# The first phase of a six-layer decoder: features in fp32 on 32-row tiles, outputs made transposed

## The diff under test

The function of the first phase is written anew, and its bodies are unrolled rather than looped. Query and key features of a tile are made together: for each of four row groups of 32, fp32 products of 32 rows go to a bank of their own, queries feature by row and keys token by row. ScalarE raises each bank (256 columns) and VectorE adds the small constant to all 1024 columns at once. Squares move from ScalarE to VectorE. The sums hold values and ones in equal widths, so outputs and their denominators come out transposed, by eight products of 32 columns each, and the division makes the transposed output directly. The value bias is folded into the output bias once. The residual enters by a product with the identity. The norm moves from VectorE to ScalarE. x is loaded once per tile, not twice.

The helper `since(eng, sem, count)` waits for the count if it is above zero.

```diff
+        p_pj, p_kv, p_o, p_y = ps(), ps(), ps(), ps()
+        p_z = [ps() for k in range(4)]
...
+            def residual(o):
+                pool.wait_ge(xl[o % 8], 16 * (o // 8 + 1))
+                since(pool, s_y, o - 1)
+                pool.tensor_tensor(xb[:, o % 2, :], x_t[:, o % 8, :], bo_all[:, :], ALU.add).then_inc(s_xb, 1)
+
+            def spread(o):
+                b = o % 2
+                pool.wait_ge(s_mv, o + 1)
+                pool.tensor_tensor(vare[:, b, :], mv[:, b, 1:2], eps[:, :], ALU.add).then_inc(s_ve, 1)
+                since(pool, s_ln, o - 1)
+                pool.tensor_tensor(neg[:, b, :], mv[:, b, 0:1], mone[:, :], ALU.mult).then_inc(s_ng, 1)
+                pool.wait_ge(s_ve, o + 1)
+                pool.tensor_tensor(rstd[:, b, :], vare[:, b, :], half[:, :], ALU.pow).then_inc(s_rs, 1)
+                pool.wait_ge(s_ng, o + 1)
+                pool.wait_ge(s_rs, o + 1)
+                pool.tensor_tensor(nmr[:, b, :], neg[:, b, :], rstd[:, b, :], ALU.mult).then_inc(s_nm, 1)
+
+            for t in STEPS:
+                if live(t - 1):
+                    residual(t - 1)
+                if live(t - 2):
+                    spread(t - 2)
 
         @block.tensor
         def _(pe):
...
-                b = t.at(1)
-                if b.there:
-                    if b.opens:
-                        pe.wait_ge(ready, 6)
-                    done(pe, s_kl, b, 2)
-                    freed(pe, s_ek, b, 1)
-                    i = b.buf(2)
-                    products(pe, p_zk[:, :], k_h[:, i, :], k_l[:, i, :], ft_h[:, :], ft_l[:, :], stop=False)
-                    pe.matmul(p_zk[:, :], ks_h[:, i, :].bitcast(F32R), nm_h[:, :].bitcast(F32R), start=False,
-                              stop=False)
-                    pe.matmul(p_zk[:, :], ks_l[:, i, :].bitcast(F32R), nm_h[:, :].bitcast(F32R), start=False,
-                              stop=True).then_inc(s_zk, 1)
-                if t.there:
-                    done(pe, s_kc, t)
-                    done(pe, s_qe, t)
-                    freed(pe, s_ot, t, 1)
-                    for g in range(G):
-                        mm = pe.matmul(p_on[:, 4 * g * VW:4 * (g + 1) * VW], eq[:, t.buf(2), g, :],
-                                       kvm[:, t.buf(2), 4 * g:4 * g + 4, :], start=True, stop=True)
-                    mm.then_inc(s_on, 1)
-                if b.there:
-                    done(pe, s_q, b, 4)
-                    freed(pe, s_eq, b, 1)
-                    for g in range(G):
-                        out = p_zq[:, g * P:(g + 1) * P]
-                        pe.matmul(out, ft[:, g * P:(g + 1) * P], qT[:, b.buf(2), :], start=True, stop=False)
-                        mm = pe.matmul(out, nm[:, g * P:(g + 1) * P], qs[:, b.buf(2), :], start=False, stop=True)
-                    mm.then_inc(s_zq, 1)
...
+            def features(z):
+                pe.wait_ge(s_q2, z + 1)
+                since(pe, s_ex, z)
+                i = z % 2
+                for part in range(4):
+                    for r in range(4):
+                        rows, cols = slice(32 * r, 32 * r + 32), slice(P * r, P * r + P)
+                        w = (ft, nm)[part % 2][rows, cols]
+                        src = (qk, qk2)[part % 2][rows, i, part // 2, :]
+                        out = p_z[r][:, P * (part // 2):P * (part // 2) + P]
+                        lhs, rhs = (w, src) if part < 2 else (src, w)
+                        mm = pe.matmul(out, lhs, rhs, start=(part % 2 == 0), stop=(part % 2 == 1), skip_group_check=True)
+                mm.then_inc(s_z, 1)
+
+            def turned(a):
+                pe.wait_ge(xl[a % 8], 16 * (a // 8 + 1))
+                since(pe, s_q, 2 * a)
+                since(pe, s_v, a)
+                pe.transpose(p_pj[:, 0:P], x_t[:, a % 8, :], idn[:, :]).then_inc(s_tr, 1)
+
+            def project(a):
+                pe.wait_ge(s_xc, a + 1)
+                x = xT[:, a % 2, :]
+                pe.matmul(p_pj[:, P:2 * P], wq_s, x, start=True, stop=True)
+                pe.matmul(p_pj[:, 2 * P:3 * P], wk_s, x, start=True, stop=True)
+                pe.matmul(p_pj[:, 3 * P:4 * P], x, wv_s, start=True, stop=True).then_inc(s_pj, 1)
+
+            def gathered(t):
+                pe.wait_ge(s_ee, t + 1)
+                pe.wait_ge(s_v, t + 1)
+                since(pe, s_kc, t)
+                for g in range(4):
+                    mm = pe.matmul(p_kv[:, 64 * g:64 * g + 64], e[:, t % 3, g, P:2 * P], va[:, t % 4, g, :, :],
+                                   start=True, stop=True)
+                mm.then_inc(s_kv, 1)
+
+            def spread_out(v):
+                pe.wait_ge(s_kc, v + 1)
+                since(pe, s_oT, v)
+                for part in range(2):
+                    for g in range(4):
+                        mm = pe.matmul(p_o[32 * g:32 * g + 32, P * part:P * part + P],
+                                       kvm[:, v % 2, g, part, :], e[:, v % 3, g, 0:P],
+                                       start=True, stop=True, skip_group_check=True)
+                mm.then_inc(s_o, 1)
+
+            def output(o):
+                pe.wait_ge(s_oT, o + 1)
+                pe.wait_ge(s_xb, o + 1)
+                since(pe, s_ln, o)
+                pe.matmul(p_y[:, 0:P], oT[:, o % 2, :], wo_s, start=True, stop=False)
+                pe.matmul(p_y[:, 0:P], idn[:, :], xb[:, o % 2, :], start=False, stop=True).then_inc(s_y, 1)
+
+            for t in STEPS:
+                if live(t + 2):
+                    turned(t + 2)
+                if t == -2:
+                    pe.wait_ge(consts, n_consts)
+                    pe.wait_ge(blank, 5)
+                    pe.wait_ge(ready, 3)
+                    pe.matmul(p_y[:, 0:P], bv_w[:, :], wo_s, start=True, stop=True).then_inc(s_bw, 1)
+                    pe.wait_ge(ready, n_ready)
+                if live(t + 1):
+                    features(t + 1)
+                if live(t - 2):
+                    output(t - 2)
+                if live(t + 2):
+                    project(t + 2)
+                if live(t):
+                    gathered(t)
+                if live(t - 1):
+                    spread_out(t - 1)
 
         @block.scalar
         def _(act):
...
+            def copy_x(a):
+                act.wait_ge(s_tr, a + 1)
+                since(act, s_pj, a - 1)
+                act.copy(xT[:, a % 2, :], p_pj[:, 0:P]).then_inc(s_xc, 1)
+
+            def copy_qk(a):
+                act.wait_ge(s_pj, a + 1)
+                since(act, s_z, a - 1)
+                for k in range(2):
+                    act.activation(qk[:, a % 2, k, :], p_pj[:, (k + 1) * P:(k + 2) * P], ACT.Identity,
+                                   bias=b_s[:, k:k + 1]).then_inc(s_q, 1)
+
+            def copy_v(a):
+                since(act, s_kv, a - 3)
+                act.copy(va[:, a % 4, :, 0, :],
+                         p_pj[:, 3 * P:4 * P].rearrange("p (g c) -> p g c", g=4)).then_inc(s_v, 1)
+
+            def raised(z):
+                act.wait_ge(s_z, z + 1)
+                since(act, s_ee, z - 1)
+                for r in range(4):
+                    ins = act.activation(ex[:, z % 2, r, :], p_z[r][:, 0:2 * P], ACT.Exp, bias=lnm[:, :])
+                ins.then_inc(s_ex, 1)
+
+            def norm(o):
+                act.wait_ge(s_nm, o + 1)
+                since(act, stored[o % 4], 16 * (o // 4))
+                act.activation(y_t[:, o % 4, :], p_y[:, 0:P], ACT.Identity, scale=rstd[:, o % 2, :],
+                               bias=nmr[:, o % 2, :]).then_inc(s_ln, 1)
+
+            for t in STEPS:
+                if live(t + 2):
+                    copy_x(t + 2)
+                if live(t - 3):
+                    norm(t - 3)
+                if live(t + 1):
+                    raised(t + 1)
+                if live(t + 2):
+                    copy_qk(t + 2)
+                    copy_v(t + 2)
 
         @block.vector
         def _(dve):
...
+            dve.tensor_copy(bv_w[:, :], b_s[:, 2:3].broadcast_to([P, P])).then_inc(ready, 1)
+            dve.tensor_scalar(ft[:, :], fn_s[:, 0, :], root, None, ALU.mult).then_inc(ready, 1)
+            dve.tensor_scalar(nm[:, :], fn_s[:, 1, :], root * root, None, ALU.mult).then_inc(ready, 1)
+            dve.wait_ge(s_bw, 1)
+            dve.tensor_tensor(bo_all[:, :], p_y[:, 0:P], bo_s[:, :], ALU.add).then_inc(ready, 1)
+
+            def squares(a):
+                dve.wait_ge(s_q, 2 * a + 2)
+                since(dve, s_z, a - 1)
+                dve.tensor_tensor(qk2[:, a % 2, :, :], qk[:, a % 2, :, :], qk[:, a % 2, :, :], ALU.mult).then_inc(s_q2, 1)
+
+            def lifted(z):
+                dve.wait_ge(s_ex, z + 1)
+                since(dve, s_o, z - 2)
+                dve.tensor_scalar(e[:, z % 3, :, :].rearrange("p g c -> p (g c)"),
+                                  ex[:, z % 2, :, :].rearrange("p g c -> p (g c)"), small, None,
+                                  ALU.add).then_inc(s_ee, 1)
+
```

(166 more changed lines are left out.)

98 lines of the change are left out of this document (removed).

## What the kernel has to compute

```python
def _apply_kernel(x, orf):
    m, d_k = orf.shape                                   # 32, 8
    proj = jnp.einsum('bhld,md->bhlm', x, orf) / d_k ** 0.25
    norm = jnp.sum(x * x, axis=-1, keepdims=True) / (2.0 * math.sqrt(d_k))
    return (jnp.exp(proj - norm) + EPS) / math.sqrt(m)
q, k, v = (split(x @ W.T + b) for W, b in ((Wq, bq), (Wk, bk), (Wv, bv)))
q_phi, k_phi = _apply_kernel(q, orf), _apply_kernel(k, orf)
kv = jnp.einsum('bhlm,bhld->bhmd', k_phi, v)             # within each tile of 128 tokens
ksum = jnp.sum(k_phi, axis=2)
out = jnp.einsum('bhlm,bhmd->bhld', q_phi, kv) / jnp.einsum('bhlm,bhm->bhl', q_phi, ksum)[..., None]
x = _layernorm(x + merge(out) @ Wo.T + bo, axis=-1)
```

## The kernel as it stood

| what | value |
|---|---|
| median of three runs | 1405.36 us |
| profiled execution, its time and its span | 1407.6 us, 1405.8 us |
| TensorE busy over the span | 1136.9 us (81%) |
| VectorE, ScalarE, GpSimd busy | 707.0, 622.8, 556.2 us |
| 100 to 150 us (first phase): TensorE, VectorE, ScalarE, GpSimd busy | 50.00, 30.93, 22.63, 10.92 us |
| 100 to 150 us: granted clock of TensorE | 1.00 |
| 200 to 220 us (first phase ends, the next starts): TensorE busy, granted clock | 6.28 us, 0.63 |
| 220 to 240 us (next phase): TensorE busy, granted clock | 16.53 us, 0.50 |

### Profiler output for the unedited kernel

How to read it: one execution, slowest core, us unless ns; L and a number is a source line. 1 busy time by engine, 2 the same in 40 slices (tenths; PEclk the granted TensorE clock), 3 DMA queues, 4 the chain that set the end, 5 groups by cost and what they waited for, 6 DMA issues and landing times. The chain is left out here.

```text
span 1405.8 us, 32005 instructions
## 1 busy us (share of the span) xinstructions
PE 1136.9 (81%) x11376; PEld 904.7 (64%) x11407; DVE 707.0 (50%) x2165; ACT 622.8 (44%) x1402; POOL 556.2 (40%) x1050
## 2 busy tenths in 40 slices
PE   7999977999937999999837878849888850699966
PEld 6999974666625888888625555536655540599952
DVE  3666653777736444445454555436777751121113
ACT  3444423677732333333217575625656630444423
POOL 0222222555542000000055666433438777466653
PEclk9999995999977999999959999968999975799988
DMA  1111101111031800000010000012311110322224
GB/s 49 35 34 34 34 27 42 38 42 39 28 96 40 290 27 22 22 23 15 15 49 9 24 24 22 14 55 84 97 32 53 44 36 23 66 53 55 45 71 137
DMA packets 92293, 68.43 MB, mean 49 GB/s; under 512 B 11946, under 2 KB 86085, under 8 KB 90660
## 3 DMA queue, kind: packets, MB, share of 16 engines
q1 hardware_dynamic: 84708, 58.77, 14.8%
q0 software_dynamic: 4864, 6.08, 1.6%
q10 hardware_dynamic: 2592, 1.86, 0.5%
HBM read 38.33 MB, written 29.84 MB: 48 GB/s over the span
## 5 line engine op out<-in xcount | busy, mean ns | idle before, releaser
L1758 POOL DMA_INDIRECT pairs<-L1f_yo,L1f_xg x88 | 87.9, 998 | 63.8 <-DVE L1f_yo L1883 39.1
L695 DVE TENSOR_REDUCE L0x_nmax<-bank 128x4 bf16<-128x512 f32 x128 | 81.5, 678 | 49.1 <-PE bank L409 49.1
L695 DVE TENSOR_REDUCE L1x_nmax<-bank 128x4 bf16<-128x512 f32 x128 | 81.8, 681 | 47.2 <-PE bank L409 47.2
L94 PE MATMUL bank<-L0f_a_high,L0f_h_high 128*128 128x512 f32 x256 | 102.7, 401 | 3.3 <-DVE L0f_a_low L87 3.2
L1503 POOL TENSOR_TENSOR L0f_vare<-L0f_mv,L0f_eps 128x4 f32<-128x4 f32 x8 | 2.2, 278 | 251.5 <-DVE L0f_mv L1647 251.5
L94 PE MATMUL bank<-L0f_a_low,L0f_h_high 128*128 128x512 f32 x256 | 101.1, 395 | 0.0
L94 PE MATMUL bank<-L0f_a_high,L0f_h_low 128*128 128x512 f32 x256 | 101.0, 395 | 0.0
L550 ACT ACTIVATE L1x_probs<-bank 128x512 f32<-128x512 f32 x128 | 73.0, 603 | 26.5 <-PE bank L393 26.5
L550 ACT ACTIVATE L0x_probs<-bank 128x512 f32<-128x512 f32 x128 | 73.1, 603 | 19.8 <-PE bank L393 19.7
L1806 PEld LDWEIGHTS bank<-L1r_w,L1f_hid 128*120 128x120 f32 x704 | 80.0, 183 | 1.0
L1806 PE MATMUL bank<-L1r_w,L1f_hid 128*120 128x128 f32 x704 | 80.6, 273 | 0.0
(11 more groups left out here) (338 smaller groups left out, 3297.8 us busy)
## 6 DMA issues: line engine op xcount, KB each, us to landing
slots<-L0f_void SPq DMA_DIRECT2D x4, 1340.6 KB, 17.8
L1f_xg<-slots SPq DMA_DIRECT2D x8, 670.3 KB, 5.8
pairs<-L0f_zero SPq DMA_DIRECT2D x4, 1024.0 KB, 19.9
L1r_w<-in_e SPq DMA_DIRECT2D x2, 2048.0 KB, 8.9
L1f_ab<-pairs SPq DMA_DIRECT2D x16, 256.0 KB, 3.8
L0a_x<-in_x SPq DMA_DIRECT2D x32, 64.0 KB, 1.8
L0a_xr<-in_x SPq DMA_DIRECT2D x32, 64.0 KB, 1.9
between<-L0a_y SPq DMA_DIRECT2D x32, 64.0 KB, 1.6
```

Of the source, the lines that this page charges most:

```text
L94: mm = pe.matmul(out, w.bitcast(F32R), x.bitcast(F32R), start=start and k == 0, stop=stop and k == 2)
L695: dve.tensor_reduce(nmax[:, m % 2, 32 * g:32 * g + 4], bank_of("rows", m, g).rearrange("p (h k) -> p h k", k=P), AX_X, ALU.max, negate=Tru ...
L1758: pool.indirect_dma_start(parts[3], bass.IndirectOffsetOnAxis(ap=at, axis=0), yo[0:TS, e % 2, t, :], None, bounds_check=TOP_K * NB * P - 1 ...
```

## On the chip

The kernel now needs 3.0% less time.

The changed kernel takes 1361.72 us (median of four runs, 1360.7 to 1367.2) against 1405.3 us before. The ratio is 0.9699, 95% interval 0.9678 to 0.972: faster by 43.6 us.

The account below looks back on a forecast made before the run. TensorE bounds the first phase at 5.89 us a tile, then a loop between engines at 4.4 us: 32 tiles save 48 us, about 3 us return, and 1405 minus 45 gives 1360 us, 8 times in 10 within 1338 to 1386.

Parts of the forecast that it names:

- TensorE sets the pace before: In the first phase's steady part TensorE sets the pace, 5.89 us a tile; what leaves it leaves the time.
- 1.2 us for features, 0.6 us for outputs: On TensorE in the first phase, row and column tiles run side by side, replacing 3.92 us of features and outputs.
- Then a loop of features, exponentials, lift, mask and squares takes 4.4 us: After the change a first-phase loop between engines sets the pace at 4.4 us, above TensorE's some 4.0 us.
- The exponentials: Loop term of the first phase: four exponentials of 256 columns per tile, put at about 1.4 us.
- the four handovers: Loop term of the first phase: four handovers in the loop between engines, each put at under 0.1 us.
- 48 us, of which 3 us come back at the ends: 32 first-phase tiles times 5.89 minus 4.4 us gives 48 us; folded bias and deeper pipeline return about 3 us.
- The way to the other side: TensorE waits about a tenth of each tile, its clock halves, 4.0 us become 8.0, kernel about 1472 us; slower 0.09.

## Review

### Why the prediction was right

**The main cause.** TensorE was the pace of the first phase, and the change cuts its work there: from 5.89 us a tile to some 3.65 us (by estimate, 4.26 us less three gaps of 0.2 us before its weight loads). A tile took 5.89 us before and takes 4.26 us after, since a loop through ScalarE and VectorE is longer than what TensorE has left. What makes the new products cheap is that four of 32 rows run side by side: with the same products on all 128 rows, zero blocks included, a tile took 6.9 us and the kernel 1448.3 us, 86.6 us above the changed kernel and slower than before the change. The Trainium skill's page TensorEngine Tiling (Array Packing) says under Key Properties that different tiles can execute weight loads and matmuls in parallel. The traces agree: sixteen feature products of 32 rows start in four parts 0.22 to 0.33 us apart, those of 128 rows in four parts 0.9 us apart. The other parts of the rebuild (outputs made transposed, the norm on ScalarE, the unrolled bodies, one load of x) were not undone one by one, so what each of them is worth stays open.

**"TensorE sets the pace before": right.** With four products of 0.22 us per tile taken out of the kernel before, and nothing else changed, the first phase ended 23.6 us earlier and the kernel took 1381.9 instead of 1406.1 us. Of 0.89 us per tile, 0.74 us came through. At some 5.06 us per tile the old arrangement was close to its next bound: the output product then started 0.06 us after VectorE's copy of its input, instead of 0.95 us. So it seems that less work on TensorE alone would not have reached 4.26 us; no run shows it.

**"1.2 us for features, 0.6 us for outputs": right.** The prediction read both from tiles of the second phase; measured, the features take 1.2 us and the outputs 0.65 us.

**"Then a loop of features, exponentials, lift, mask and squares takes 4.4 us": right as to the loop, 0.14 us too long.** By starts in the trace: features to exponentials 1.25, exponentials to lift 1.60, lift to mask 0.61, mask to squares 0.34, squares to features 0.47, together 4.27 us. The exponentials were put too short at 1.4 us; the lift (VectorE's addition of the small constant, put at 0.7 us) and the four handovers (put at up to 0.1 us each) were put too long. The mask (VectorE's product that keeps each head's own block) and the squares were put at 0.4 us each without a row, and take 0.42 and 0.41 us. With the reciprocal cut from 0.95 to 0.25 us the tile stayed at 4.26 us, so this loop is that long by itself.

**The loop is not alone, which the prediction didn't see.** With the lift cut to one column and GpSimd's residual (its addition of the folded bias to x) left out, the tile is 4.26 us too: there the loop from the squares through reciprocal, division, output product, projections, sums and mask holds it. The reciprocal of 128 columns, 0.95 us, had no term in the prediction. With lift and reciprocal both cut, TensorE's list from the features to the sums, with mask and squares, gives 4.42 us, by estimate some 4.17 us with squares of normal length. Three bounds thus lie within some 0.1 us, and cutting one gains next to nothing: with the lift alone cut a tile took 4.51 us, since GpSimd's residual then holds up the squares, and the kernel 1366.7 us; with the reciprocal alone cut 4.26 us and 1359.0 us.

**"48 us, of which 3 us come back at the ends": right in size, and partly by luck.** From the first to the 32nd tile's features it took 182.3 us before (13.19 to 195.46) and 134.3 us after (13.66 to 148.00), 47.9 us less. The first features start 0.5 us later, and from the 32nd to the start of the second phase it takes 18.1 instead of 15.7 us. So 45.0 us remain; the medians differ by 43.6 us. But the 48 us came from a tile of 4.4 us. With the measured 4.26 us, 32 tiles give 52 us; most of what took it back to 47.9 us is that there are only 31 distances between 32 features (1.6 us) and that the first two of them are still 5.0 and 5.6 us long after the change (2.1 us more than two tiles). The prediction had no term for either, and its loop, put 0.14 us too long, made up for both. The rows for this, of the kernel before and of the changed one:

```profile
13.19 0.77 PE L94 MATMUL bank<-L0a_ft_high,L0a_k_high 128*128 128x512 f32 x1
...
195.46 0.48 PE L94 MATMUL bank<-L0a_ft_high,L0a_k_high 128*128 128x512 f32 x1
...
211.14 2.66 POOL L291 MEMSET L0x_va<- 128x3072 f32 x1 [3.12 <-POOLq L125]
```

```profile
13.66 0.81 PE L1188 MATMUL bank<-L0a_qk,L0a_feat 32*128 32x128 f32 x8
...
148.00 0.50 PE L1188 MATMUL bank<-L0a_qk,L0a_feat 32*128 32x128 f32 x8 [0.28 <-DVE L0a_qk L1316]
...
166.11 2.66 POOL L291 MEMSET L0x_va<- 128x3072 f32 x1 [3.20 <-POOLq L125]
```

**The way to the other side didn't come.** The prediction named it as TensorE waiting a tenth of each tile, its clock granted at half for that, and the kernel at 1472 us. TensorE's weight loads do stand still for some 0.6 us of each tile, in three pieces of 0.2 us, two of them behind VectorE and one without a releaser in the rows; its products still cover 49.33 of the 50 us from 100 to 150 us. The clock is granted at 1.00 from 50 to 150 us, the upper of its two levels: pieces of this length did not bring it down.

### What to carry to other kernels

When an engine is the pace, price the next loop before believing in its whole gain: add up starts, not lengths, along every chain that comes back to the same instruction, the one through the slow reciprocal as well. Weights that are zero outside 32-row blocks are worth splitting into row tiles with a bank each: here that was 2.6 us per tile between 6.9 and 4.26 us. When a balanced loop is cut, look at which operations of VectorE and GpSimd now fall on the same time.

### What was not expected of the hardware

Some operations of VectorE and GpSimd hold each other up. Between the squares and the residual the one that starts later pays. The squares (two inputs, 256 columns) take 416 ns alone and 658 ns when they start 0.08 us after GpSimd's residual. With the reciprocal cut, the order is the reverse: the squares start first and keep 416 ns, and the residual takes 659 instead of 456 ns. Beside the reciprocal, which reads a bank, the residual keeps its 456 ns (in the changed kernel it starts at 101.08, the reciprocal at 100.98). GpSimd's power operation on a single column takes 1063 ns in the changed kernel, where it starts 0.04 us after VectorE's lift, and 551 ns where the lift is cut to one column. It pays when it starts first as well: 783 ns with the reciprocal cut, where it starts 0.05 us before the lift (102.34 and 102.39), and 945 ns with the products on all 128 rows, where it starts 0.21 us before it. In both it ends 0.04 us after the lift, which keeps its 694 ns. Instruction groups of the kernel with the lift cut, 30 to 150 us:

```profile
L1316 DVE TENSOR_TENSOR L0a_qk<-L0a_qk 128x256 f32<-128x256 f32 x27 | 17.8, 658 | 0.0
...
L1162 POOL TENSOR_TENSOR L0a_rstd<-L0a_vare,L0a_half 128x1 f32<-128x1 f32 x26 | 14.3, 551 | 0.0
...
L1153 POOL TENSOR_TENSOR L0a_xb<-L0a_x,L0a_bo_all 128x128 f32<-128x128 f32 x27 | 12.3, 457 | 0.0
```

and of the kernel with the reciprocal cut:

```profile
L1163 POOL TENSOR_TENSOR L0a_rstd<-L0a_vare,L0a_half 128x1 f32<-128x1 f32 x29 | 22.7, 783 | 0.0
...
L1154 POOL TENSOR_TENSOR L0a_xb<-L0a_x,L0a_bo_all 128x128 f32<-128x128 f32 x28 | 18.4, 659 | 0.0
...
L1317 DVE TENSOR_TENSOR L0a_qk<-L0a_qk 128x256 f32<-128x256 f32 x28 | 11.7, 416 | 0.0
```

The Trainium skill's page SBUF — State Buffer says under "SBUF: two separate sides" that GpSimd and VectorE share a pair of ports as an exclusive lock, when VectorE's operation runs in a 2-port mode, or has two inputs in SBUF while GpSimd's reads SBUF; whichever starts first gets the pair for the whole instruction, and the other fully blocks. For squares and residual the order agrees, and the amount nearly: the later one loses 0.13 to 0.14 us less than the earlier one still has to run. The squares lose 0.24 us where the residual has 0.38 us left, the residual 0.20 us where the squares have 0.34 us left. The power operation that starts after the lift fits too (0.51 us lost, 0.65 us left), but the one that starts before it does not: it should have kept its length, and took 783 and 945 ns. Why was not tried.

The reciprocal costs far more per column than VectorE's mask: 250 ns for 16 columns and 951 ns for 128, so 6.3 ns per column (701 ns over 112 columns), where the mask takes 423 ns for all of 256 columns.
